# Nine tables looked up by one-hot products instead of ten, the tenth gathered

## The chip, the cores and the metric

The kernel runs on one core of one Trainium2 chip. Times are device microseconds of one execution; the metric is the median of the runs, lower is better. The engines are named as in the profile: PE is TensorE (PEld its weight loads), DVE is VectorE, ACT is ScalarE, POOL is GpSimd, SP is SyncE. The DMA queues of SP, ACT and POOL move data while the engines compute.

## The reference

A tower of a recommendation model over 2048 samples. Each sample has 26 indices, one for each of 26 tables of rows of 128 numbers (tables of 1000, 1250, 12500 and 125000 rows; twelve have 1000), and a dense vector of 128.

```python
e = jnp.stack([tbl_0[ids[:, 0]], ..., tbl_25[ids[:, 25]]], axis=1)   # 26 rows of 128 per sample
T = jnp.concatenate([dense[:, None, :], e], axis=1)                  # 27 vectors
Z = jnp.einsum('bnd,bmd->bnm', T, T)
z = Z[:, iu0, iu1]                                                   # the 351 pairs above the diagonal
h = jnp.concatenate([z, r_dense], axis=1)
h = jnp.maximum(h @ W_top1 + b_top1, 0.0)                            # 479 -> 512
h = jnp.maximum(h @ W_top2 + b_top2, 0.0)                            # 512 -> 256
y = h @ W_top3                                                       # 256 -> 1
```

## The kernel before

The 2048 samples are 16 tiles of 128, and two tiles make a unit (`UNITS` is 8). The buffer `T` holds, for each sample, the 27 vectors in columns. A vector gets there in one of two ways.

**Looked up by products.** `plan` (line 22) picks `ONEHOT` of the tables with 1000 rows. Of each, the rows lie in SBUF as 8 blocks of 125, split into a high and a low part (`lead`, `rest` on DVE, `hi_out` on ACT, once, in the first units). For a unit of 256 samples DVE compares the indices with the 8 block numbers (`compare`, line 464: 8 instructions a table, into one of two `hot` buffers), and PE multiplies each block's two parts with the result (`look`, line 745: 16 matmuls a table). `LOOKS` says which tables share a PSUM bank; ACT copies a bank to `T` (`look_out`).

**Gathered.** Of all other tables POOL fetches 128 rows a tile by an indirect DMA, one instruction a table and tile (`gather`, line 411), into `rows`, which has room for two tiles. PE transposes each table's 128 rows through the identity (`turn`, line 767), and ACT copies them to `T` (`turn_out`). The tables are worked on in rounds, which `plan` makes of runs of neighbouring tables, four at most in one: a round has one wait for its gathers, one PSUM bank and one copy. There are five rounds; the last one has the dense vector too. Before overwriting a round of `rows`, POOL waits for the transposes of two tiles earlier (`turned`, line 419); PE waits for `rows_landed` ahead of a round (line 770).

The order on each engine is written out by hand. On POOL it is tile by tile and round by round, with nothing else in the stream. On PE a unit from the second on goes: rounds 0 to 4 of its even tile with the look-ups 3 to 5 between them, round 0 of its odd tile, `layer2` of two units before, `products` of the even tile, rounds 1 to 4 of the odd tile with the look-ups 0 to 2 of the next unit and `layer1` of the unit before between them, `products` of the odd tile. `products` makes the pair products by small matmuls, DVE copies them to `gram`, SP sends them through DRAM and back as `pairs` for `layer1`.

At the end (lines 924 to 947) the last tile's rounds alternate with `layer1` of unit 6; behind its round 4 stand the last `layer1` matmuls, `products` of the last tile, `layer2` of unit 6, and then both halves of the last unit's layers. SP queues the loads of the tables, of the dense vectors and of the weights, and the way through DRAM.

Of the kernel before, what the change touches and what calls it, by code (L numbers as in the profile page):

```python
# [11 lines left out]
ACT = mybir.ActivationFunctionType  # L12

P = 128
ONEHOT = 10
RING = 4
MAX_ROUND = 4
LOW_BITS = 12
# [3 lines left out]
def plan(table_rows):  # L22

    nt = len(table_rows)
    least = min(table_rows)
    small = [f for f in range(nt) if table_rows[f] == least]
    first = ONEHOT - 7
    onehot = sorted(small[-7:] + small[:first])
    runs = []
    for n in range(nt + 1):  # L30
        if n - 1 in onehot:
            continue
        if runs and runs[-1][-1] == n - 1 and len(runs[-1]) < MAX_ROUND:
            runs[-1].append(n)
        else:
            runs.append([n])
    return onehot, runs[1:] + runs[:1]
# [26 lines left out]
def dlrm_tower(nc, r_dense, ids, tables, W1, b1, W2, b2, W3, out):  # L64
    B, NT = ids.shape
    D = r_dense.shape[1]
# [5 lines left out]
    UNITS = TILES // 2  # L72
    END = UNITS - 1
    Q = 2 * P
    NJ, NI = 4, P // 4
    F1C, F2C = F1 // P, F2 // P
    PC = -(-PAIRS // P)
    MC = NV // PC
    KP = MC * HALF
    K = ONEHOT  # L80

    LOOKS_FIRST = ((1, 0), (3, 2), (5, 4), (6, 7), (8,), (9,))
    LOOKS = ((0, 2), (4, 6), (7, 8), (9, 1), (3,), (5,))
    WHOLE = (1, 3, 5)
    IDS_PLACE = 7
    onehot, rounds = plan([t.shape[0] for t in tables])
    NR = len(rounds)
# [3 lines left out]
    V = tables[onehot[0]].shape[0]  # L91
    CH = 8
    VP = V // CH
    VP16 = VP // 16 * 16
    assert VP * CH == V and VP <= P and V <= 2048 and D == P and F1C == 4 and F2C == 2 and K % 2 == 0
    assert NV % 2 == 1 and MC * PC == NV and KP <= P and 18 * NV <= 512 and dense_round == NR - 1
    w1_pieces = pair_weight_pieces(NV, HALF, MC)
    STORED = 16 * NJ
# [6 lines left out]
    with ExitStack() as ctx:  # L105
        def sb(name, shape, dt):
            return ctx.enter_context(nc.sbuf_tensor(name, shape, dt))
# [4 lines left out]
        def sem(name):  # L112
            return ctx.enter_context(nc.semaphore(name))
# [4 lines left out]
        hot = sb("hot", [P, 2, CH, Q], F32R)  # L118
# [11 lines left out]
        ids_all = sb("ids_all", [P, TILES, NT], I32)  # L130
        ids_first = sb("ids_first", [P, NT], I32)
        ids_near = sb("ids_near", [P, 2, K, Q], F16)
        ident = sb("ident", [P, P], F32)
        minus_row = sb("minus_row", [P, 1], F32)
# [40 lines left out]
        ids_hot_ready = sem("ids_hot_ready")  # L175
# [3 lines left out]
        ids_relative = sem("ids_relative")  # L179
# [30 lines left out]
        def looks(u):  # L210
            return LOOKS if u else LOOKS_FIRST

        looked_first = [k for g in LOOKS_FIRST for k in g]
        looked = [k for g in LOOKS for k in g]

# [4 lines left out]
        def split_count(k):  # L220

            return looked.index(k) + 1
# [18 lines left out]
        order = list(START)  # L241
# [1 line left out]
            order += first_half(u) + second_half(u)  # L243
        order += [("turn", END, 1, r) for r in range(NR)]
        use_of = {key: i for i, key in enumerate(order)}
        assert NR == 5 and K == 10 and len(use_of) == len(order) == UNITS * (len(LOOKS) + 2 * NR)

        def bank_of(key):
            return use_of[key] % RING
# [1 line left out]
        def spread_bank(j):  # L251

            return [mlp_ps[:, 1].rearrange("p f q -> p (f q)"), gram_ps[:, 0], gram_ps[:, 1],
                    mlp_ps[:, 0].rearrange("p f q -> p (f q)"), look_ps[:, 3]][j]
# [51 lines left out]
        def _(sp):  # L306
            def load_raw(k):
                if k not in WHOLE and in_turn.index(k) >= 3:
                    sp.wait_ge(lo_ready, in_turn.index(k) - 2)
                src = tables[onehot[k]].rearrange("(p c) d -> p c d", c=CH)  # L310
                sp.dma_start(raw[k][0:VP16], src[0:VP16]).then_inc(raw_landed[k], 16)
                sp.dma_start(raw[k][VP16:VP], src[VP16:VP]).then_inc(raw_landed[k], 16)

            def load_dense(u, l):
                t = 2 * u + l
                if u > 0:
                    sp.wait_ge(turned, NR * (t - 1))
                sp.dma_start(rows[:, l, place[0], :], dense_v[:, t, :]).then_inc(dense_landed[l], 16)

            def load_ids_near(u):  # L320
                if u >= 2:
                    sp.wait_ge(hot_ready, K * (u - 1))
                sp.dma_start(ids_near[:, u % 2], ids_rows[u:u + 1].rearrange("u k q -> u (k q)")
                             .to_broadcast([P, K * Q])).then_inc(ids_near_landed[u % 2], 16)
# [51 lines left out]
            load_raw(8)  # L376
            sp.wait_ge(ids_rows_stored, 16)
            load_ids_near(1)
            load_raw(9)
            load_dense(0, 1)  # L380
            load_pair_weights(2)
            for u in range(END):
# [51 lines left out]
        def _(dve):  # L434
# [13 lines left out]
            def rest(k):  # L448

                i = split_count(k) - 1  # L450
                dve.wait_ge(top_ready, i + 1)
                if k in WHOLE:
                    dve.wait_ge(hi_ready, i + 1)

                for c in range(0, CH, 2):
                    minus = nc.vector.tensor_tensor(tab_lo[:VP, k, c:c + 2], raw[k][:VP, c:c + 2],  # L456
                                                    top[2 if k in WHOLE else i % 2][:VP, c:c + 2], ALU.subtract)
                minus.then_inc(lo_ready, 1)
# [5 lines left out]
            def compare(u, at):  # L464

                k = (looked if u else looked_first)[at]
                if u == 0:
                    dve.wait_ge(ids_relative, k // 2 * 2 + 2)
                else:
                    dve.wait_ge(ids_relative, K * (u + 1))  # L470
                if K * u + at >= 2:
                    dve.wait_ge(hot_looked, K * u + at - 1)
                for c in range(CH):
                    eq = nc.vector.tensor_scalar(hot[:VP, at % 2, c], ids_near[:VP, u % 2, k], float(c), None,  # L474
                                                 ALU.is_equal)
                eq.then_inc(hot_ready, 1)

# [48 lines left out]
            dve.wait_ge(ids_landed, 16)  # L526
            ids_hot_v = ids_hot[:, 0:K * TILES].rearrange("p (t k) -> p t k", k=K)
            nc.vector.tensor_copy(ids_hot_v[:, :, 0:1], ids_all[:, :, onehot[0]:onehot[0] + 1]).then_inc(ids_hot_ready, 1)
            nc.vector.tensor_copy(ids_hot_v[:, :, 1:3], ids_all[:, :, onehot[1]:onehot[2] + 1]).then_inc(ids_hot_ready, 1)
            nc.vector.tensor_copy(ids_hot_v[:, :, 3:], ids_all[:, :, onehot[3]:onehot[-1] + 1]).then_inc(ids_hot_ready, 1)  # L530

            compare(0, 0)
            split(looked_first[1])
# [15 lines left out]
            for u in range(END):  # L549
                gram_out(u, 0)  # L550
                for at in range(2, 6):
                    compare(u + 1, at)
                if u > 1:
                    y_out(u - 2)
                if u == 0:
                    dense_out(u, 1)
                    lead(WHOLE[0])
                    compare(u + 1, 6)
                    rest(WHOLE[0])
                else:  # L560
                    compare(u + 1, 6)
                    compare(u + 1, 7)
                    dense_out(u, 1)
                gram_out(u, 1)
                if u == 0:
                    lead(WHOLE[1])
                    compare(u + 1, 7)
                    rest(WHOLE[1])
                compare(u + 1, 8)
                if u == 0:  # L570
                    lead(WHOLE[2])
                compare(u + 1, 9)
                if u == 0:
                    rest(WHOLE[2])
                if u + 2 < UNITS:
                    compare(u + 2, 0)
                dense_out(u + 1, 0)
                if u + 2 < UNITS:
                    compare(u + 2, 1)
# [9 lines left out]
        def _(act):  # L589
            def hi_out(k):  # L590
                i = split_count(k) - 1
                act.wait_ge(top_ready, i + 1)
                nc.scalar.copy(tab_hi[:VP, k], top[2 if k in WHOLE else i % 2][:VP]).then_inc(hi_ready, 1)

            def spread_out(j):
                act.wait_ge(ids_spread, j + 1)
                nc.scalar.activation(ids_near[:VP, 0, 2 * j:2 * j + 2], spread_bank(j)[:VP].rearrange(
                    "p (k q) -> p k q", k=2), ACT.Identity, bias=minus_row[:VP]).then_inc(ids_relative, 2)

            def make_relative(u):  # L600
                act.wait_ge(ids_near_landed[u % 2], 16 * ((u + 1) // 2))
# [61 lines left out]
            act.wait_ge(ids_turned, 1)  # L663
            nc.scalar.copy(ids_t[:, 0:Q], mlp_ps[0:K, 0, 0]).then_inc(ids_t_ready, 1)
            act.wait_ge(minus_row_ready, 1)
            for j in range(K // 2):
                spread_out(j)
            hi_out(0)
            look_out(0, 0)
# [1 line left out]
            for g in range(4):  # L671
                cnt = min(2, UNITS - 1 - 2 * g)
# [11 lines left out]
            hi_out(8)  # L684
            look_out(0, 3)
            turn_out(0, 0, 2)
            hi_out(9)
            look_out(0, 4)
            turn_out(0, 0, 3)
            turn_out(0, 0, 4)  # L690
# [47 lines left out]
        def _(pe):  # L738
# [129 lines left out]
            for k in range(K):  # L868
                mm = pe.matmul(spread_bank(k // 2)[:, k % 2 * Q:(k % 2 + 1) * Q], ident_half[:, k], ids_t[:, 0:Q],
                               start=True, stop=True)  # L870
                if k % 2 == 1:
                    mm.then_inc(ids_spread, 1)
            look(0, 0)
            pe.wait_ge(ids_relative, K)
            for t in range(2, TILES):
                g, at = (t // 2 - 1) // 2, (t - 2) % 4
# [93 lines left out]
```

## Time and profile before

| | |
|---|---|
| median of 3 runs | 361.11 us (361.08 to 362.06) |
| the profiled execution | 361.37 us |
| its span | 359.6 us (359.56) |
| PE, busy share | 95% |
| POOL, busy share | 71% |
| DVE, busy share | 62% |
| ACT, busy share | 48% |
| mean granted TensorE clock | 0.995 |

The span runs from the first to the last instruction of the profiled execution; what lies outside it is launch and end. A busy share counts only the time in which an engine executes: the time that an engine spends in issuing the next instruction is idle time in the profile and is put down to "issue". The chain that ended last goes back from the last instruction, at each step to what released it.

### The profile page before, as it was taken

The numbers are of one execution on the slowest core, as the hardware profiler recorded it, in microseconds if no ns is written. First come the engines' busy times: TensorE is split into PE (matmuls) and PEld (weight loads), VectorE is DVE, ScalarE is ACT, GpSimd is POOL, SyncE is SP. The second block draws the span as 40 slices with busy tenths as digits, with TensorE's granted clock in tenths as the row PEclk, the third lists the DMA queues.
The fourth block names the chain that finished last, engine by engine and source line by source line (L and its number), as shares of the span: only waits on it lengthen the run. The fifth ranks groups of instructions, "written<-read, shape, count | busy, mean of one in ns | idle before, by whom it ended". The sixth has DMA issues, their size and how long they took to land.

```text
span 359.6 us, 9930 instructions
## 1 busy us (share of the span) xinstructions
PE 340.2 (95%) x4044; PEld 318.3 (89%) x4044; DVE 224.5 (62%) x815; ACT 173.2 (48%) x220; POOL 254.5 (71%) x263
## 2 busy tenths in 40 slices
PE   3998699779999999999999999999999999999997
PEld 1897699768989999999989999999989999998896
DVE  3989968886825667384936568383946569344121
ACT  4266836563467325761357424861357423562511
POOL 6777777777777777777777777777777777777100
PEclk9999999989999999999999999999999999999999
DMA  7998241254525521255124621256114411253330
GB/s 194 242 252 238 60 137 54 80 140 116 192 60 129 179 60 46 71 145 161 53 58 115 166 84 52 60 137 173 54 58 103 133 54 53 60 137 99 78 48 17
DMA packets 45879, 39.07 MB, mean 109 GB/s; under 512 B 32931, under 2 KB 39114, under 8 KB 45835
## 3 DMA queue, kind: packets, MB, share of 16 engines
q1 hardware_dynamic: 36014, 21.40, 22.7%
q0 software_dynamic: 8192, 16.79, 17.0%
q8 instruction: 32, 0.52, 0.6%
q10 hardware_dynamic: 1628, 0.25, 0.5%
q14 instruction: 13, 0.10, 0.1%
HBM read 32.40 MB, written 6.02 MB: 107 GB/s over the span
## 4 chain that ended last, share of the span: by engine, by line
PE 82%; DVE 12%; issue 2%; DMA 2%; ACT 1%; SPq 1%; DVEq 0%
PE look_ps L763 33%; PE gram_ps L790 15%; PE mlp_ps L810 13%; DVE hot L474 8%; PE look_ps L773 7%; PE mlp_ps L820 7%; PE look_ps L754 3%; DVE tab_lo L456 2%; DMA w<-in_tbl_dram 2%; PE look_ps L831 1%; DVE mlp_ps L445 1%; PE look_ps L853 1%; ACT T L625 1%; DVE gram L445 1%; PE gram_ps L831 0%
## 5 line engine op out<-in xcount | busy, mean ns | idle before, releaser
L425 POOL DMA_INDIRECT rows<-in_tbl_dram,ids_all x240 | 236.5, 985 | 73.1 <-issue 71.0
L474 DVE TENSOR_SCALAR hot<-ids_near 125x256 fp32r<-125x256 f16 x640 | 148.0, 302 | 42.7 <-PE look_ps L763 36.9
L763 PE MATMUL look_ps<-hot,tab_hi 125*128 125x256 f32 x616 | 155.1, 291 | 7.9 <-DVE hot L474 5.4
L763 PE MATMUL look_ps<-hot,tab_lo 125*128 125x256 f32 x616 | 150.8, 284 | 0.0
L763 PEld LDWEIGHTS look_ps<-hot,tab_hi 125*128 125x128 f32 x616 | 118.2, 192 | 10.6 <-issue 4.3
L763 PEld LDWEIGHTS look_ps<-hot,tab_lo 125*128 125x128 f32 x616 | 118.5, 192 | 0.1
L625 ACT COPY T<-look_ps 128x384 f32<-128x384 f32 (+1 forms) x80 | 84.1, 1100 | 54.6 <-PE look_ps L773 54.6
L617 ACT COPY T<-look_ps 128x512 f32<-128x512 f32 x32 | 38.7, 1208 | 78.8 <-PE look_ps L763 78.8
L497 DVE COPY gram<-gram_ps 128x486 f32<-128x486 f32 (+1 forms) x64 | 38.6, 607 | 39.0 <-PE gram_ps L790 31.7
L790 PEld LDWEIGHTS gram_ps<-T 128*54 128x54 f32 x2048 | 53.5, 130 | 8.1 <-issue 4.3
L790 PE MATMUL gram_ps<-T 128*54 128x54 f32 x2048 | 55.8, 214 | 2.7 <-DVE gram L497 1.7
L773 PE MATMUL look_ps<-ident,rows 128*128 128x128 f32 x272 | 41.4, 277 | 0.0
L810 PE MATMUL mlp_ps<-pairs,w 117*128 117x256 f32 x168 | 41.0, 379 | 0.0
L773 PEld LDWEIGHTS look_ps<-ident,rows 128*128 128x128 f32 x272 | 31.5, 141 | 2.4
L810 PEld LDWEIGHTS mlp_ps<-pairs,w 117*128 117x128 f32 x168 | 30.1, 190 | 3.3
L487 DVE COPY dense<-T 128x128 f32<-128x128 f32 x16 | 5.2, 322 | 36.4 <-ACT T L625 36.4
L640 ACT ACTIVATE h<-mlp_ps,bias 128x128 f32<-128x128 f32 x56 | 16.1, 377 | 20.9 <-PE mlp_ps L810 20.9
L820 PE MATMUL mlp_ps<-w,h 128*128 128x256 f32 x112 | 25.4, 380 | 0.0
L820 PEld LDWEIGHTS mlp_ps<-w,h 128*128 128x128 f32 x112 | 20.7, 190 | 2.6
L425 POOL DMA_INDIRECT rows<-in_tbl_dram,ids_first x16 | 17.3, 1082 | 5.7 <-issue 4.6
L602 ACT ACTIVATE ids_near<-ids_near,minus_row 125x2560 f16<-125x2560 f16 x7 | 17.1, 2438 | 0.4 <-DMA ids_near<-ids_rows 0.4
L810 PE MATMUL mlp_ps<-dense,w 128*128 128x256 f32 x56 | 16.7, 379 | 0.0
(74 smaller groups left out, 139.3 us busy)
## 6 DMA issues: line engine op xcount, KB each, us to landing
dots<-gram SPq DMA_DIRECT2D x28, 182.2 KB
ids_near<-ids_rows SPq DMA_DIRECT2D x7, 640.0 KB
rows<-in_tbl_dram,ids_all POOLq DMA_INDIRECT x240, 2.5
T<-in_tbl_dram SPq DMA_DIRECT2D x5, 448.0 KB
pairs<-dots SPq DMA_DIRECT2D x14, 117.0 KB
rows<-in_r_dense_dram SPq DMA_DIRECT2D x16, 64.0 KB
gram<-in_tbl_dram SPq DMA_DIRECT2D x2, 448.0 KB
pairs<-dots SPq DMA_DIRECT2D x7, 104.0 KB
```

Source lines behind the costliest of these rows:

```text
L425: pool.indirect_dma_start(rows[:, t % 2, place[n], :], None, tables[n - 1], bass.IndirectOffsetOnAxis(ap=index[:, n - 1:n].bitcast(U32), a ...
L474: eq = nc.vector.tensor_scalar(hot[:VP, at % 2, c], ids_near[:VP, u % 2, k], float(c), None, ALU.is_equal)
L497: nc.vector.tensor_copy(gram[:, :, :, l * NI + first:l * NI + end], gram_ps[:, b % 2, 0:2 * (end - first) * NV] .rearrange("p (i s n) -> p ...
L602: nc.scalar.activation(ids_near[:VP, u % 2], ids_near[:VP, u % 2], ACT.Identity, bias=minus_row[:VP]).then_inc(ids_relative, K)
L617: nc.scalar.copy(T_unit(u)[:, :, :, n0:n1 + 1:n1 - n0].rearrange("p l q n -> p n l q"), src.rearrange("p (n l q) -> p n l q", n=2, l=2)).t ...
L625: nc.scalar.copy(T_tile(u, l)[:, :, n:n + cnt].rearrange("p q n -> p n q"), look_ps[:, bank_of(("turn", u, l, r)), 0:cnt * P].rearrange("p ...
L640: relu = nc.scalar.activation(by_sample[:, g], by_pair[:, g], ACT.Relu, bias=bias1[:, f:f + 1])
L763: mm = pe.matmul(dst, w[:VP, k, c], hot[:VP, slot, c], start=(c == 0 and half == 0), stop=(c == CH - 1 and half == 1))
L773: mm = pe.transpose(look_ps[:, bank, i * P:(i + 1) * P], rows[:, l, place[n], :], ident[:])
L790: mm = pe.matmul(gram_ps[64 * g:64 * g + 2 * NV, b % 2, at:at + 2 * NV], src[:, g, i], src[:, g, i], start=True, stop=True)
L810: mm = pe.matmul(mlp_ps[:, f * 2 // F1C, f % 2], w1[:kk, c, f * P:(f + 1) * P], rhs, start=(c == 0), stop=(c == PC))
L820: mm = pe.matmul(mlp_ps[:, 0, l], h1[:, c, l * P:(l + 1) * P], w2[:, c], start=(c == 0), stop=(c == F1C - 1))
```

## The change

`ONEHOT` goes from 10 to 9: `plan` now leaves table 7 to the gathers, 17 of a tile and not 16. The rounds had 3, 4, 4, 3 and 2 gathers and have 3, 4, 4, 4 and 2. The groups of look-ups keep their number, six a unit; tables 9 and 1 shared one, and table 1 (in the new numbering) has it alone. The other edits follow from an odd number of tables: which `hot` buffer a compare takes, how many indices the last spread of the first unit handles, and which columns the copies of the indices take. One load, one split and one `hi_out` of a table at the start are gone.

```diff
-ONEHOT = 10
+ONEHOT = 9
...
-    LOOKS_FIRST = ((1, 0), (3, 2), (5, 4), (6, 7), (8,), (9,))
-    LOOKS = ((0, 2), (4, 6), (7, 8), (9, 1), (3,), (5,))
+    LOOKS_FIRST = ((1, 0), (3, 2), (5, 4), (6,), (7,), (8,))
+    LOOKS = ((0, 2), (4, 6), (7, 8), (1,), (3,), (5,))
...
             load_ids_near(1)
-            load_raw(9)
             load_dense(0, 1)
...
                 if u == 0:
-                    dve.wait_ge(ids_relative, k // 2 * 2 + 2)
+                    dve.wait_ge(ids_relative, min(k // 2 * 2 + 2, K))
...
-                    eq = nc.vector.tensor_scalar(hot[:VP, at % 2, c], ids_near[:VP, u % 2, k], float(c), None,
+                    eq = nc.vector.tensor_scalar(hot[:VP, (K * u + at) % 2, c], ids_near[:VP, u % 2, k], float(c), None,
                                                  ALU.is_equal)
...
-                compare(u + 1, 8)
                 if u == 0:
                     lead(WHOLE[2])
-                compare(u + 1, 9)
+                compare(u + 1, 8)
...
-            for j in range(K // 2):
+            for j in range((K + 1) // 2):
                 spread_out(j)
...
-            hi_out(9)
             look_out(0, 4)
```

The order on POOL, the gathers of the last tile from its round 2 on (a tile's round begins where the row waits for `turned`; `tbl_12` is the table of column 12). Before:

```order
L425 DMA rows<-in_tbl_12_dram,ids_all 128x128 [waits turned]
L425 DMA rows<-in_tbl_13_dram,ids_all 128x128
L425 DMA rows<-in_tbl_14_dram,ids_all 128x128
L425 DMA rows<-in_tbl_15_dram,ids_all 128x128
L425 DMA rows<-in_tbl_16_dram,ids_all 128x128 [waits turned]
L425 DMA rows<-in_tbl_17_dram,ids_all 128x128
L425 DMA rows<-in_tbl_18_dram,ids_all 128x128
L425 DMA rows<-in_tbl_0_dram,ids_all 128x128 [waits turned]
L425 DMA rows<-in_tbl_1_dram,ids_all 128x128
```

The order on POOL at the same place, now:

```order
L424 DMA rows<-in_tbl_11_dram,ids_all 128x128 [waits turned]
L424 DMA rows<-in_tbl_12_dram,ids_all 128x128
L424 DMA rows<-in_tbl_13_dram,ids_all 128x128
L424 DMA rows<-in_tbl_14_dram,ids_all 128x128
L424 DMA rows<-in_tbl_15_dram,ids_all 128x128 [waits turned]
L424 DMA rows<-in_tbl_16_dram,ids_all 128x128
L424 DMA rows<-in_tbl_17_dram,ids_all 128x128
L424 DMA rows<-in_tbl_18_dram,ids_all 128x128
L424 DMA rows<-in_tbl_0_dram,ids_all 128x128 [waits turned]
L424 DMA rows<-in_tbl_1_dram,ids_all 128x128
```

Table 7 has come in ahead, each table from 8 to 18 has moved one place back, and round 3 has four gathers in place of three; nothing else is in the stream.

The order on PE, rounds 2 and 3 of a unit's even tile and the start of the look-up behind them (`rows_landed0_3` is the landing of the even tile's round 3, `look_free` a free PSUM bank). Before:

```order
L773 MATMUL look_ps<-ident,rows 128x128 [waits look_free,rows_landed0_2]
L773 MATMUL look_ps<-ident,rows 128x128 x3
L773 MATMUL look_ps<-ident,rows 128x128 [waits look_free,rows_landed0_3]
L773 MATMUL look_ps<-ident,rows 128x128 x2
L763 MATMUL look_ps<-hot,tab_hi 128x256 [waits hot_ready,look_free]
```

The order on PE at the same place, now:

```order
L771 MATMUL look_ps<-ident,rows 128x128 [waits look_free,rows_landed0_2]
L771 MATMUL look_ps<-ident,rows 128x128 x3
L771 MATMUL look_ps<-ident,rows 128x128 [waits look_free,rows_landed0_3]
L771 MATMUL look_ps<-ident,rows 128x128 x3
L761 MATMUL look_ps<-hot,tab_hi 128x256 [waits hot_ready,look_free]
```

Round 3 has one transpose more, and nothing stands between the two rounds, before or now. Lines of the changed kernel are one or two lower than before.

## Rows read from the trace of the kernel before

**Rows 1.** The page, busy time: us, share of the span, instructions; then its chain.

```profile
PE 340.2 (95%) x4044; PEld 318.3 (89%) x4044; DVE 224.5 (62%) x815; ACT 173.2 (48%) x220; POOL 254.5 (71%) x263
...
PE 82%; DVE 12%; issue 2%; DMA 2%; ACT 1%; SPq 1%; DVEq 0%
```

**Rows 2.** Instructions by line: busy us, mean ns of one, idle before and its releasers.

```profile
L425 POOL DMA_INDIRECT rows<-in_tbl_dram,ids_all x240 | 236.5, 985 | 73.1 <-issue 71.0 <-PE look_ps L773 2.1
...
L474 DVE TENSOR_SCALAR hot<-ids_near 125x256 fp32r<-125x256 f16 x640 | 148.0, 302 | 42.7 <-PE look_ps L763 36.9 <-ACT ids_near L597 2.8 <-PE look_ps L754 1.2
```

**Rows 3.** POOL in order of time: start, duration, instruction, idle before it.

```profile
2.64 1.10 POOL L425 DMA_INDIRECT rows<-in_tbl_dram,ids_first  x1 [1.08 <-DMA ids_first<-in_ids_dram]
...
68.97 1.02 POOL L425 DMA_INDIRECT rows<-in_tbl_dram,ids_all  x1 [0.30 <-issue]
...
124.14 0.94 POOL L425 DMA_INDIRECT rows<-in_tbl_dram,ids_all  x1 [0.30 <-issue]
...
129.13 1.03 POOL L425 DMA_INDIRECT rows<-in_tbl_dram,ids_all  x1 [0.30 <-issue]
...
134.29 1.03 POOL L425 DMA_INDIRECT rows<-in_tbl_dram,ids_all  x1 [0.30 <-issue]
135.62 1.02 POOL L425 DMA_INDIRECT rows<-in_tbl_dram,ids_all  x1 [0.30 <-issue]
...
150.93 0.95 POOL L425 DMA_INDIRECT rows<-in_tbl_dram,ids_all  x1 [0.30 <-PE look_ps L773]
...
191.77 0.94 POOL L425 DMA_INDIRECT rows<-in_tbl_dram,ids_all  x1 [0.30 <-PE look_ps L773]
...
333.18 0.94 POOL L425 DMA_INDIRECT rows<-in_tbl_dram,ids_all  x1 [0.30 <-issue]
```

**Rows 4.** The gathers' line from 120 us on: what ended POOL's idle time, landing.

```profile
  issue: 50.0, 164
  PE look_ps L773: 1.5, 5
...
DMA to landing us min/median/max: 2.4/2.5/3.6
```

**Rows 5.** The chain that ended last: start us, us, what.

```profile
77.41 3.21 PE look_ps L763 x16
...
149.94 0.91 PE look_ps L773 x7
...
155.46 1.92 PE look_ps L763 x16
...
159.62 0.33 PE look_ps L773 x3
159.95 3.46 PE mlp_ps L820 x16
...
200.78 3.46 PE mlp_ps L820 x16
...
337.59 0.34 PE look_ps L773 x3
```

**Rows 6.** DVE in order of time, two pieces beside the gathers of rows 3.

```profile
124.17 0.61 DVE L497 COPY gram<-gram_ps 128x432 f32<-128x432 f32 x1 [0.23 <-PE gram_ps L790]
...
132.87 3.89 DVE L474 TENSOR_SCALAR hot<-ids_near 125x256 fp32r<-125x256 f16 x16 [0.54 <-PE look_ps L763]
```

**Rows 7.** One microsecond: busy us of each engine, granted clock (PEclk), DMA share, GB/s.

```profile
79.00:80.00 1.00, 1.00 (x7) 1.00 (x7) 0.28 (x2) 0.00 (x0) 0.72 (x1) 0.50 0.21 61
```

**Rows 8.** PE in order of time, the look-up behind a wait.

```profile
77.41 0.35 PE L763 MATMUL look_ps<-hot,tab_hi 125*128 125x256 f32 x1 [1.95 <-DVE tab_lo L456]
```

More of the change, by code:

```diff
@@ L94, in dlrm_tower @@
     VP16 = VP // 16 * 16
-    assert VP * CH == V and VP <= P and V <= 2048 and D == P and F1C == 4 and F2C == 2 and K % 2 == 0
+    assert VP * CH == V and VP <= P and V <= 2048 and D == P and F1C == 4 and F2C == 2
     assert NV % 2 == 1 and MC * PC == NV and KP <= P and 18 * NV <= 512 and dense_round == NR - 1
@@ L245, in dlrm_tower @@
         use_of = {key: i for i, key in enumerate(order)}
-        assert NR == 5 and K == 10 and len(use_of) == len(order) == UNITS * (len(LOOKS) + 2 * NR)
+        assert NR == 5 and K == 9 and len(use_of) == len(order) == UNITS * (len(LOOKS) + 2 * NR)
         def bank_of(key):
@@ L528, in _ @@
             nc.vector.tensor_copy(ids_hot_v[:, :, 0:1], ids_all[:, :, onehot[0]:onehot[0] + 1]).then_inc(ids_hot_ready, 1)
-            nc.vector.tensor_copy(ids_hot_v[:, :, 1:3], ids_all[:, :, onehot[1]:onehot[2] + 1]).then_inc(ids_hot_ready, 1)
-            nc.vector.tensor_copy(ids_hot_v[:, :, 3:], ids_all[:, :, onehot[3]:onehot[-1] + 1]).then_inc(ids_hot_ready, 1)
+            nc.vector.tensor_copy(ids_hot_v[:, :, 1:2], ids_all[:, :, onehot[1]:onehot[1] + 1]).then_inc(ids_hot_ready, 1)
+            nc.vector.tensor_copy(ids_hot_v[:, :, 2:], ids_all[:, :, onehot[2]:onehot[-1] + 1]).then_inc(ids_hot_ready, 1)
             compare(0, 0)
@@ L595, in spread_out @@
             def spread_out(j):
+                cnt = min(2, K - 2 * j)
                 act.wait_ge(ids_spread, j + 1)
-                nc.scalar.activation(ids_near[:VP, 0, 2 * j:2 * j + 2], spread_bank(j)[:VP].rearrange(
-                    "p (k q) -> p k q", k=2), ACT.Identity, bias=minus_row[:VP]).then_inc(ids_relative, 2)
+                nc.scalar.activation(ids_near[:VP, 0, 2 * j:2 * j + cnt], spread_bank(j)[:VP, 0:cnt * Q].rearrange(
+                    "p (k q) -> p k q", k=cnt), ACT.Identity, bias=minus_row[:VP]).then_inc(ids_relative, cnt)
             def make_relative(u):
@@ L870, in _ @@
                                start=True, stop=True)
-                if k % 2 == 1:
+                if k % 2 == 1 or k == K - 1:
                     mm.then_inc(ids_spread, 1)
```

## The prediction

> **What bounds the kernel now.** I read the page first [rows 1]: TensorE (PE) is busy 95% of the span and holds 82% of the chain that ended last, so it looks like a kernel bound by PE alone. GpSimd (POOL) reads 71%, but that number hides something. The gathers by line [rows 2] show 985 ns busy each and 73.1 us of idle time ahead of the 240, of which 71.0 us is "issue" and only 2.1 us a wait for PE. So the third view is POOL in order of time [rows 3]: the first gather starts at 2.64, the last (the 256th) at 333.18, and what lies between two of them is either 1.25 us (the four from 124.14 to 129.13 take 4.99) or 1.33 us (134.29 to 135.62). In 330.54 us it issues 255 times after the first, 1.296 us each on average, and rests nowhere. 71% busy is an engine at its limit, because 0.30 us of every gather's period is not counted as work.
>
> Fourth, the slack between the two. From 120 us on a gather lands 2.4 to 3.6 us after its issue, 2.5 in the median [rows 4]. Tile 7's first gather starts at 150.93 [rows 3], the third of its round 0 two periods later at 153.4; it lands near 155.9, and PE turns that round from 159.62, behind the look-up that ends there [rows 5]: 3.7 us of slack, and I found none smaller among the tiles 4 to 15. Both engines need the same time for a unit: PE goes from layer two of one unit at 159.95 to that of the next at 200.78, 40.83 us [rows 5]; POOL's 32 gathers from tile 7's first to tile 9's take 191.77 - 150.93 = 40.84 [rows 3]. POOL is 3.7 us ahead of PE, and neither gains on the other.
>
> **The change part by part.** PE loses one table's product in each of 8 units: 16 matmuls, 1.92 us in the chain [rows 5], 8 x 1.92 = 15.4 us. It gains one transpose for each of 16 tiles at 0.33 / 3 = 0.11 us [rows 5], 1.8 us. Net 13.6 us less, of a unit 40.83 - 1.92 + 0.22 = 39.1 us.
>
> VectorE loses 64 of 640 compares (148.0 us for all [rows 2]) and one split of a table. ScalarE loses one cast, writes half as much for the group that held tables 1 and 9, and a 512-wide instead of a 384-wide copy in round 3. SP loses one table load. These I cost at nothing as work: ScalarE and VectorE have 52% and 38% of the span free [rows 1], and what hides them is POOL's stream. Were that cover gone they would be worth at most the 13.6 us of PE with which they are in step. The wider copy of round 3 could reach the end of the kernel, but round 4 lands two gathers, 2.5 us, behind it, and ScalarE has that time: nothing.
>
> POOL gains 16 gathers, 256 to 272. This is the term that decides. The floor of the period is 4.99 / 4 = 1.2475 us. Before, 255 x 1.2475 = 318.1, so 330.54 has 12.4 us above the floor: 6.45 in the first 48 gathers, which end at 68.97 [rows 3] (66.33 - 59.88), and 5.98 in the other 207, 0.029 us each. The longer ones lie beside VectorE's compares: at 134.29 and 135.62 a run of 16 compares is under way and they take 1.03 and 1.02; at 124.14 there is a copy from PSUM and it takes 0.94 [rows 3, 6]. At 0.08 us each, 5.98 us is some 75 longer ones of 207. After, there are 72 compares beside 34 gathers where there were 80 beside 32, a factor of 0.85. So: 271 x 1.2475 = 338.1; start 6.0 (a split fewer); then 223 x 0.029 x 0.85 = 5.5; first start 2.64. The last gather starts at 352.2 in place of 333.18, 19.0 us later. The bounds of this: without any contention behind the start 346.7, with the old rate of it 353.2, with every gather at 1.33 363.1.
>
> The Trainium skill, GPSIMD Engine Reference, § 8 Key points, says that GpSimd shares its SBUF interfaces with VectorE and is held up by VectorE's instructions in two-port modes or with two SBUF inputs. The pairs of rows just named agree (1.03 against 0.94), and by it the relief could be up to all of the 5.5 us, the sum 373; I keep the factor from the counts, as it stands.
>
> Before, POOL's stream ended unseen; now it lies on the path. PE, 1.7 us a unit faster, meets a POOL that needs 34 x 1.2475 + 0.8 = 43.3 us a unit: 4.2 us of waiting in each, and the slack of 3.7 us is used up before tile 5 is turned (5 gathers more by then, 6.4 us). From there PE follows POOL. Where it will wait follows from the rounds: from round 0 of an even tile to that of the odd one PE needs 159.62 - 149.94 = 9.7 us now [rows 5], 7.8 after, so from there to the next even tile 31.3 of the 39.1; POOL needs 21.6 for that tile, and PE comes 9.6 us late; it wins 4.8 us back at round 1 and 2.7 at round 2 (a look-up lies between); from round 2 to round 3 it has only 4 transposes (0.44 us) while 4 gathers take 5.1, and waits some 2.6 us there, and 1.6 us at round 0 of the odd tile.
>
> The end: the last gather starts at 352.2, lands at 354.7, PE takes it at 354.8 (0.1 us for the hand-over is my choice). From the same place before, 337.59 [rows 5], to the end of the span (359.56) the chain is 22.0 us of copies, products, layer two and the last unit's layers, nearly all PE, in the same written order after. It can't be moved ahead of the wait, because the program puts layer two of the unit before and the first half of the last unit behind the products. The span: 354.8 + 22.0 = 376.8, against 359.56. The profiled execution took 361.37 with that span, 1.81 more: 378.6; the median of the runs shown is 361.11, 0.26 below it, so **378.4 us**, 17.3 us or 4.8% slower.
>
> **Rivals.**
> *Half clock at the end.* Waiting PE loses its clock in the trace of before: it waited 1.95 us until 77.41 [rows 8], soon after which the granted clock stood at 0.50 (1.2 GHz) [rows 7], and the 16 matmuls from 77.41 took 3.21 us instead of 1.92 [rows 5]. After, PE waits about 1.6 us at round 3 and 1.2 us at round 4 of the last tile with little work in between. One such spell among the 22.0 us of the end costs 1.3 us by that row, two of them 2.6: 379.7 to 381.0. Against it: each of the two waits is shorter than that one. In the units before the last, the 4.2 us of waiting swallow it.
> The Trainium skill, TensorE: Matmul & The Clock Gate, § HAM oscillation, says that waits between bursts of matmuls throttle the clock again and again; by that rule the granted clock dips in most units, and the end differs by 1.3 to 2.6 us.
>
> *The gathers stay hidden (faster).* If POOL is today paced by PE rather than by itself, it has room, and PE's 13.6 us come through: 347.5 us. For it: equal periods, 40.83 and 40.8, and 5 waits put down to PE [rows 4]. Against it: those 5 make 1.5 us, 0.3 each, as much as the 50.0 / 164 us of issue ahead of all others [rows 4]; and the rows of tile 7 that PE turned at 159.62 are overwritten from 191.77 on, 32 us later [rows 3, 5]. It decides at the period: no slower than today needs a last start at 334.9, (334.9 - 2.64) / 271 = 1.226 us, and 347.5 needs 1.176; the shortest period in the trace is 1.2475, with which alone the end is 366 us.
>
> *Gathers collide more.* PE's waits stretch the compares along POOL's stream; with every gather at 1.33 us the last starts at 363.1 and the time is 389. Against it: fewer compares, and only some 75 of 207 are longer now.
>
> **How the numbers follow.** Forecast (POOL paces, the end at full clock): 0.78, with 376 to 381 as its own range (from half of the contention that I count to its old rate, and up to 1.1 us more of landing). Half clock at the end: 0.14. More collisions, or a landing later than 3.6 us: 0.04. Hidden gathers: 0.04, of which 0.03 faster. The range 375 to 383 leaves out most of the last two and the far end of the relief. A measurement here can tell about 0.3% from no change: faster 0.03, same 0.01, slower 0.96.
>
> **What would show it.** POOL: 272 gathers without a wait for PE, the last starting at 351 to 354, periods again 1.25 and 1.33, about 11 of 34 the longer one. PE: waits for the gathers' landing at its transposes, some 4 us a unit, longest at round 3 of even tiles; busy share near 85%; the chain goes through POOL and no longer through PE alone. From the last transpose to the end 22 us. The mean granted clock falls below 0.995. Wrong if POOL waits for PE, if periods under 1.24 us appear, or if PE is still busy without gaps.

## The result and the profile after

The changed kernel takes 378.28 us in the median of 10 runs (376.86 to 379.21); the kernel before 361.97 us (10 runs). The ratio is 1.0443, with a 95% interval of 1.0418 to 1.0467: 4.4% slower. The profiled execution took 378.36 us, its span is 376.6 us, the mean granted clock 0.973 (0.995 before).

The page of the changed kernel, busy time (us, share of the span, instructions) and the engines of the chain that ended last:

```profile
PE 335.8 (89%) x3931; PEld 311.3 (83%) x3931; DVE 208.7 (55%) x746; ACT 172.6 (46%) x219; POOL 268.2 (71%) x279
...
POOL 39%; PE 32%; issue 13%; DMA 7%; ACT 4%; DVE 3%; POOLq 0%; SPq 0%; DVEq 0%; ACTq 0%
```

Beside [rows 1], PE has gone from 95% to 89%, and the chain from 82% PE to 39% POOL plus 13% issue, most of it POOL's own. The PE that is left in the chain is partly the start and the end of the kernel, and partly stretches that the chain enters where a pause of POOL is put down to PE. There are 8 such pauses, 0.30 us each like nearly all the others (71.33 below is one), so POOL was not held up in them. POOL's busy share is 71% in both. An engine with the same share ended unseen before and sets the time now, so the share alone says nothing about whether an engine is at its limit.

POOL of the changed kernel in order of time (start, duration, instruction, idle before it):

```profile
2.77 1.10 POOL L424 DMA_INDIRECT rows<-in_tbl_dram,ids_first  x1 [1.22 <-DMA ids_first<-in_ids_dram]
...
71.33 0.95 POOL L424 DMA_INDIRECT rows<-in_tbl_dram,ids_all  x1 [0.30 <-PE look_ps L771]
...
128.83 0.94 POOL L424 DMA_INDIRECT rows<-in_tbl_dram,ids_all  x1 [0.30 <-issue]
...
133.82 1.02 POOL L424 DMA_INDIRECT rows<-in_tbl_dram,ids_all  x1 [0.30 <-issue]
135.15 1.03 POOL L424 DMA_INDIRECT rows<-in_tbl_dram,ids_all  x1 [0.30 <-issue]
136.48 0.94 POOL L424 DMA_INDIRECT rows<-in_tbl_dram,ids_all  x1 [0.30 <-issue]
...
351.85 0.94 POOL L424 DMA_INDIRECT rows<-in_tbl_dram,ids_all  x1 [0.30 <-issue]
```

The answer to [rows 3]: the same 1.33 us from 133.82 to 135.15 and the same 0.30 us ahead of every gather, 272 of them instead of 256, and the last starts at 351.85 instead of 333.18. These 18.7 us are more than the span's 17.0: before, PE came to the last gather 1.9 us after it had landed (337.59 - 333.18 - 2.5, [rows 3 to 5]), and now it takes it at once, while the end behind it is 0.2 us longer.

PE of the changed kernel in order of time: all places from 240 us on at which it waits ahead of a transpose.

```profile
245.04 0.66 PE L771 MATMUL look_ps<-ident,rows 128*128 128x128 f32 x4 [2.71 <-DMA rows<-in_tbl_dram,ids_all]
...
250.27 0.55 PE L771 MATMUL look_ps<-ident,rows 128*128 128x128 f32 x3 [0.39 <-DMA rows<-in_tbl_dram,ids_all]
...
288.26 1.11 PE L771 MATMUL look_ps<-ident,rows 128*128 128x128 f32 x4 [3.19 <-DMA rows<-in_tbl_dram,ids_all]
...
331.84 0.65 PE L771 MATMUL look_ps<-ident,rows 128*128 128x128 f32 x4 [2.73 <-DMA rows<-in_tbl_dram,ids_all]
...
352.34 0.66 PE L771 MATMUL look_ps<-ident,rows 128*128 128x128 f32 x4 [0.75 <-DMA rows<-in_tbl_dram,ids_all]
...
354.37 0.52 PE L771 MATMUL look_ps<-ident,rows 128*128 128x128 f32 x3 [0.50 <-issue]
```

The four-transpose waits at 245.04, 288.26 and 331.84 stand 43.2 and 43.6 us apart: one in each unit, at round 3 of its even tile. 43.4 us is POOL's time for 34 gathers (34 of the 220 periods from 71.33 to 351.85).

The chain of the changed kernel around one of these waits, and at the end (start us, us, what):

```profile
284.61 3.61 DMA rows<-in_tbl_dram,ids_all
288.26 1.11 PE look_ps L771 x4
289.38 2.97 PE look_ps L761 x16
292.35 0.33 PE look_ps L771 x3
292.68 1.91 PE look_ps L761 x16
...
354.37 0.53 PE look_ps L771 x3
354.92 0.93 ACT T L624
355.89 3.49 PE gram_ps L788 x128
359.38 3.65 PE mlp_ps L818 x16
363.03 3.57 PE look_ps L829 x32
366.61 1.73 PE look_ps L851 x8
```

The gather lands, PE transposes at once, and the 16 matmuls behind it take 2.97 us where the next 16 take 1.91. Windows of the changed kernel behind two of the waits and at the end (busy us of PE, PEld, DVE, ACT, POOL with counts, then the granted clock, DMA share, GB/s) say why:

```profile
246.00:247.00 1.00, 1.00 (x11) 1.00 (x10) 0.00 (x0) 0.94 (x1) 0.69 (x2) 1.00 0.78 201
...
289.00:290.00 1.00, 1.00 (x6) 1.00 (x5) 0.00 (x0) 0.59 (x1) 0.69 (x2) 0.50 0.78 197
290.00:291.00 1.00, 1.00 (x7) 1.00 (x6) 0.00 (x0) 0.59 (x1) 0.70 (x2) 0.50 0.39 99
...
338.00:377.00 39.00, 34.73 (x422) 30.77 (x420) 9.52 (x24) 10.41 (x22) 11.34 (x12) 1.00 0.26 55
```

Behind the wait that ends at 288.26 the granted clock stands at 0.50 (1.2 GHz) from 289 to 291; behind the one that ends at 245.04 it stayed at 1.00. In the last 39 us it is 1.00 throughout, and from the last transpose at 354.37 the end takes 376.6 - 354.37 = 22.2 us, against 22.0 from 337.59 before [rows 5].

### The profile page after: what moved, and what is told of

Its sections match the earlier page's. It is cut to its first block, busy times and chain, and to the rows that moved or that the text cites. A ratio compares the mean times of both kernels' runs of the same rounds, so it can differ in the third digit from the quotient of the medians.

```text
span 376.6 us, 9636 instructions
## 1 busy us (share of the span) xinstructions
PE 335.8 (89%) x3931; PEld 311.3 (83%) x3931; DVE 208.7 (55%) x746; ACT 172.6 (46%) x219; POOL 268.2 (71%) x279
## 4 chain that ended last, share of the span: by engine, by line
POOL 39%; PE 32%; issue 13%; DMA 7%; ACT 4%; DVE 3%; POOLq 0%; SPq 0%; DVEq 0%; ACTq 0%
POOL rows L424 39%; PE look_ps L761 11%; PE gram_ps L788 6%; PE mlp_ps L808 4%; PE look_ps L771 4%; DMA rows<-in_tbl_dram,ids_all 3%; PE mlp_ps L818 3%; DVE hot L473 2%; DMA ids_rows<-rows 2%; DMA ids_near<-ids_rows 2%; ACT T L624 2%; PE look_ps L752 1%; PE look_ps L829 1%; PE look_ps L851 1%; DMA ids_all<-in_ids_dram 1%
## 5 line engine op out<-in xcount | busy, mean ns | idle before, releaser
L424 POOL DMA_INDIRECT rows<-in_tbl_dram,ids_all x255 | 248.8, 976 | 77.7 <-issue 75.3
L473 DVE TENSOR_SCALAR hot<-ids_near 125x256 fp32r<-125x256 f16 x576 | 134.2, 304 | 62.6 <-PE look_ps L761 54.4
L761 PE MATMUL look_ps<-hot,tab_hi 125*128 125x256 f32 x552 | 144.8, 300 | 3.2 <-DVE hot L473 2.0
L761 PE MATMUL look_ps<-hot,tab_lo 125*128 125x256 f32 x552 | 140.1, 291 | 0.0
L624 ACT COPY T<-look_ps 128x512 f32<-128x512 f32 (+1 forms) x80 | 88.4, 1135 | 78.2 <-PE look_ps L771 78.1
L761 PEld LDWEIGHTS look_ps<-hot,tab_hi 125*128 125x128 f32 x552 | 110.1, 199 | 5.6 <-issue 3.4
L761 PEld LDWEIGHTS look_ps<-hot,tab_lo 125*128 125x128 f32 x552 | 110.2, 200 | 0.1
L771 PE MATMUL look_ps<-ident,rows 128*128 128x128 f32 x288 | 46.9, 288 | 26.2 <-DMA rows<-in_tbl_dram,ids_all 23.2
L771 PEld LDWEIGHTS look_ps<-ident,rows 128*128 128x128 f32 x288 | 34.1, 146 | 31.7 <-DMA rows<-in_tbl_dram,ids_all 25.8
L616 ACT COPY T<-look_ps 128x512 f32<-128x512 f32 x24 | 28.9, 1206 | 62.3 <-PE look_ps L761 62.3
L612 ACT COPY T<-look_ps 128x256 f32<-128x256 f32 x24 | 16.3, 678 | 18.9 <-PE look_ps L761 18.2
```

What stands on the lines that cost most here:

```text
L424: pool.indirect_dma_start(rows[:, t % 2, place[n], :], None, tables[n - 1], bass.IndirectOffsetOnAxis(ap=index[:, n - 1:n].bitcast(U32), a ...
L473: eq = nc.vector.tensor_scalar(hot[:VP, (K * u + at) % 2, c], ids_near[:VP, u % 2, k], float(c), None, ALU.is_equal)
L612: nc.scalar.copy(T_unit(u)[:, :, :, n0], src[:, 0:Q].rearrange("p (l q) -> p l q", l=2)).then_inc(look_free, 1)
L616: nc.scalar.copy(T_unit(u)[:, :, :, n0:n1 + 1:n1 - n0].rearrange("p l q n -> p n l q"), src.rearrange("p (n l q) -> p n l q", n=2, l=2)).t ...
L624: nc.scalar.copy(T_tile(u, l)[:, :, n:n + cnt].rearrange("p q n -> p n q"), look_ps[:, bank_of(("turn", u, l, r)), 0:cnt * P].rearrange("p ...
L761: mm = pe.matmul(dst, w[:VP, k, c], hot[:VP, slot, c], start=(c == 0 and half == 0), stop=(c == CH - 1 and half == 1))
```

## The experiments

All of them were timed beside the kernel before, the first four in one session (362.20 us), the last two in another (363.06); the ratios are to that time.

**One gather fewer, PE unchanged.** From the changed kernel:

```diff
+SPARED = 8
...
-                        if n == 0:
+                        if n == 0 or n == SPARED:
                             continue
...
+            for l in range(2):
+                sp.dma_start(rows[:, l, place[SPARED], :], tables[SPARED - 1][0:P, :]).then_inc(spared_landed[l], 16)
```

> The changed kernel without POOL's 17th gather of each tile: table 7's place in both row buffers is loaded once, at the start, by a plain transfer from SP, so this table's vectors are those of fixed rows; everything on PE, DVE and ACT stays. Theory (POOL's stream of gathers paces): 256 gathers instead of 272, so the last one starts near 332, and PE, with 39.1 us a unit, is the bound again: 347.5 us (345 to 351), POOL 3 to 15 us behind nothing. Rival (the loss comes from the look-ups' new groups, from the wider round 3 or from the half clock that they bring): still above 370. Rival (both paces nearly equal once PE is shorter, POOL still paces): last start at 332 plus 26.3 is 358 us.

Measured: 358.3 us, ratio 0.9892 (0.9864 to 0.992). POOL in order of time in this kernel, its last gather:

```profile
331.74 0.95 POOL L428 DMA_INDIRECT rows<-in_tbl_dram,ids_all  x1 [0.30 <-issue]
```

What PE's transposes waited for in this kernel (us in total, times, longest):

```profile
PE look_ps L777 <- DMA rows<-in_tbl_dram,ids_all: 4.5, 5, 1.3
```

Taking 16 gathers away gives 378.3 - 358.3 = 20.0 us back, with the new look-up groups, the wide round 3 and the shorter PE all in place. The loss is the gathers'. But the 347.5 us that I expected did not come; the second rival's 358 did. PE still waits for gathers, with 16 a tile. The last one starts at 331.74, only 1.4 us earlier than at [rows 3], though PE has 13.6 us less to do by the sum: POOL runs at its own pace and was not led by PE. So even without the tenth gather PE's relief could have brought only some 4 us, down to where POOL's stream of 256 ends.

**The kernel before with one gather more.**

```diff
+                    if r == 3:
+                        if t > 0:
+                            pool.wait_ge(extra_landed, 16 * t)
+                        pool.indirect_dma_start(
+                            extra[:], None, tables[7],
+                            bass.IndirectOffsetOnAxis(ap=index[:, 7:8].bitcast(U32), axis=0),
+                        ).then_inc(extra_landed, 16)
...
+                if r == 3:
+                    pe.wait_ge(extra_landed, 16 * (2 * u + l + 1))
```

> The kernel before with one more gather a tile in round 3 (128 rows of one table into a buffer that nobody reads); ten tables looked up as before. Theory (POOL's stream paces): 272 gathers beside ten tables' compares, 2.64 + 338.1 + 6.4 + 223 x 0.029 = 353.6 for the last start, 379.9 us (378 to 382), although PE has all of its 40.83 us a unit. Rival (the change's loss lies in its new order on PE and DVE, a gather more is hidden): 361 to 363 us.

Measured: 380.94 us, ratio 1.0512 (1.048 to 1.0544). POOL in order of time in this kernel, its last gather:

```profile
354.18 0.94 POOL L427 DMA_INDIRECT rows<-in_tbl_dram,ids_all  x1 [0.30 <-issue]
```

One of its early gathers:

```profile
73.48 2.15 POOL L427 DMA_INDIRECT rows<-in_tbl_dram,ids_all  x1 [0.30 <-issue]
```

And one in the kernel before, among its first 48:

```profile
60.49 1.93 POOL L425 DMA_INDIRECT rows<-in_tbl_dram,ids_all  x1 [0.30 <-issue]
```

Ten tables looked up as before, one gather more a tile: all of the loss is there and 2.7 us more. The last gather starts 2.3 us later than in the changed kernel. Of this 0.8 us has come up by the 52nd gather (72.15 against 71.33), and 1.2 lies in the one gather at 73.48, so little is left for the tenth table's compares in the later units. Each of the three kernels with ten tables has one such gather of 1.9 to 2.2 us, none of the five with nine has; why, no run shows. Together with the first experiment, where the change's order on PE and DVE stood and the loss was gone, this shows that this order costs nothing.

**Fewer compares beside the gathers.** From the changed kernel:

```diff
-                for c in range(CH):
+                for c in range(CH if u < 2 else 1):
```

> The changed kernel with one of the eight compares of a table from unit 2 on (the other blocks of the buffer keep what the units 0 and 1 wrote, so the look-ups of the later units use old selections); all waits and increments stay. Theory (compares make the gathers beside them 0.08 us longer): nearly all gathers behind the start at 1.2475 us, last start 5 us earlier, near 347, time 373.3 us (372.5 to 374.5). Rival (the longer gathers come from something else, as the DMA traffic): last start stays near 351.9, time 378.3 us.

Measured: 373.27 us, ratio 1.0302 (1.0273 to 1.0331). The gathers by line (busy us, mean ns of one, idle before) in this kernel:

```profile
L424 POOL DMA_INDIRECT rows<-in_tbl_dram,ids_all x255 | 243.2, 954 | 77.7 <-issue 76.8 <-PE look_ps L771 0.9
```

The same line in the changed kernel:

```profile
L424 POOL DMA_INDIRECT rows<-in_tbl_dram,ids_all x255 | 248.8, 976 | 77.7 <-issue 75.3 <-PE look_ps L771 2.4
```

The idle time is the same to the tenth, the gathers themselves are 5.6 us shorter, and the time falls by 5.0 us. From the 53rd gather on, 66 of 220 took over 0.99 us in the changed kernel, and 2 of 220 here. The compares of DVE make the gathers beside them longer; the rival (DMA traffic) falls, since the edit leaves that traffic as it was.

**Half the rows in a gather.** From the changed kernel:

```diff
+                some = P if t < 2 else P // 2
...
-                            rows[:, t % 2, place[n], :], None, tables[n - 1],
-                            bass.IndirectOffsetOnAxis(ap=index[:, n - 1:n].bitcast(U32), axis=0),
+                            rows[0:some, t % 2, place[n], :], None, tables[n - 1],
+                            bass.IndirectOffsetOnAxis(ap=index[0:some, n - 1:n].bitcast(U32), axis=0),
```

> The changed kernel with gathers of 64 rows instead of 128 from tile 2 on (half of the rows of the later tiles keep what tiles 0 and 1 wrote); the number of gathers stays 272. It asks what a gather's 0.94 us are paid for. If by row: 0.47 + 0.30 = 0.77 us a period behind tile 1, POOL runs ahead until it waits for PE's transposes, PE is the bound, 347 us (345 to 351). If by instruction: no change, 378.3 us. In between (a fixed part and a part by row): POOL paces as long as a period is above 1.15 us; at 1.1 us or less the time is the 347 us of PE.

Measured: 366.71 us, ratio 1.0122 (1.0094 to 1.015). The gathers from 120 us on (duration ns min/median/max, first and last start) in this kernel:

```profile
L425 POOL DMA_INDIRECT rows<-in_tbl_dram,ids_all x181: 893/903/997, 119.8 to 340.2; - x181
```

The same in the changed kernel:

```profile
L424 POOL DMA_INDIRECT rows<-in_tbl_dram,ids_all x183: 941/947/1076, 119.8 to 351.8; - x183
```

Neither the 347 nor the 378 us, but the case between, close to the price by instruction: 64 rows fewer save 0.048 us of 0.941. With 0.30 us of issue a period is 1.2 us for half the rows. Across the whole kernel this moves the last start to 340.2, and POOL still sets the time.

**Two gathers fewer.** The first experiment with the vectors of tables 7 and 9 both loaded once:

```diff
-SPARED = 8
+SPARED = (8, 10)
```

> The changed kernel with 15 gathers a tile: the places of table 7 and table 9 are loaded once, at the start, by plain transfers from SP, so these two tables' vectors are those of fixed rows; everything on PE, DVE and ACT stays. With 16 gathers a tile POOL still set the end (358.3 us). Theory (POOL paces with 16, PE's own floor lies lower): 240 gathers, last start near 311, PE is the bound at last and shows what the product of one table was worth to it, 13.6 us: 347.5 us (346 to 351), POOL now waits for PE's transposes or ends 10 us and more ahead. Rival (PE's floor is higher than the sum says, 358.3 was PE's own time): 356 to 358.5 us.

Measured: 348.53 us, ratio 0.9615 (0.9572 to 0.9658). The page of this kernel, busy time and chain:

```profile
PE 327.1 (95%) x3931; PEld 304.7 (88%) x3931; DVE 210.4 (61%) x746; ACT 171.5 (50%) x219; POOL 237.8 (69%) x247
...
PE 80%; DVE 8%; DMA 4%; ACT 4%; issue 2%; SPq 0%; DVEq 0%; ACTq 0%
```

POOL in order of time in this kernel, its last gather:

```profile
311.77 0.94 POOL L429 DMA_INDIRECT rows<-in_tbl_dram,ids_all  x1 [0.30 <-issue]
```

PE in the chain of this kernel, layer two of one unit and of the next:

```profile
270.26 3.46 PE mlp_ps L825 x16
...
309.46 3.46 PE mlp_ps L825 x16
```

Of the kernels with nine tables, only here is PE the bound, 95% busy and 80% of the chain, and the time is 1 us from the 347.5. A unit takes PE 39.2 us, as summed, against 40.83 at [rows 5], and the time is 14.5 us below the 363.06 of the kernel before, where the sum for one table's product less was 13.6. With 16 or 17 gathers a tile this cannot be seen.

**The kernel before with fewer compares.** The same edit as in the third experiment, made to the kernel before.

> The kernel before (ten tables) with one of the eight compares of a table from unit 2 on, so the later look-ups use old selections. POOL's stream then ends some 5 us earlier (last start near 327 to 328). Theory (before the change PE sets the time, POOL follows 1.7 us behind it and unseen): no more than PE's own waits for compares go, 359 to 362 us. Rival (before the change POOL already set the time): 355 to 357 us.

Measured: 359.57 us, ratio 0.9902 (0.9867 to 0.9937). POOL in order of time in this kernel, its last gather:

```profile
328.32 0.95 POOL L425 DMA_INDIRECT rows<-in_tbl_dram,ids_all  x1 [0.30 <-issue]
```

PE in its chain, layer two of one unit and of the next:

```profile
160.59 3.46 PE mlp_ps L820 x16
...
200.96 3.46 PE mlp_ps L820 x16
```

POOL's stream ends 4.9 us earlier than at [rows 3] and the time stays within the 359 to 362 us of a kernel that PE paces. The 3.5 us below the kernel before of the same chip (363.06) are more than the waits for compares that I had in mind. The trace shows where they lie: a unit takes PE 40.37 us, 0.46 less than the 40.83 at [rows 5], in a trace of another session. Before, PE waited some 0.2 us a unit for compares (0.9 us in the four from 159 to 324), and here not at all; the other half is not separated.

Taken together, from the last gather's start to the end of the span:

| kernel | gathers | last start | span | between |
|---|---|---|---|---|
| changed | 272 | 351.85 | 376.6 | 24.8 |
| one gather fewer | 256 | 331.74 | 356.6 | 24.9 |
| before, one more | 272 | 354.18 | 379.1 | 24.9 |
| fewer compares | 272 | 346.32 | 371.5 | 25.2 |
| half the rows | 272 | 340.2 | 365.1 | 24.9 |
| before | 256 | 333.18 | 359.6 | 26.4 |
| before, fewer compares | 256 | 328.32 | 358.3 | 30.0 |
| two gathers fewer | 240 | 311.77 | 345.9 | 34.1 |

Five kernels whose last starts lie 22 us apart end 24.8 to 25.2 us behind it: POOL sets their time. The other three end later behind it: PE sets theirs, and the kernel before stands 1.6 us from the border. That is why a mixture, the tenth table gathered in one or two tiles alone, was not tried: each such tile takes 0.85 us from PE (half of 1.7) and adds 1.25 to POOL, so it could win less than 1 us, about what can be told here.

## Why the prediction was right, and where it was off

**POOL's stream sets the end.** Right: the last gather started at 351.85 against 352.2, and the two experiments with a gather more and a gather fewer move the time with the count alone. The two terms above the floor were both off and in part cancelled, which is luck. The start: 51 gathers, to 71.33, came 4.9 us above the floor (68.56 - 51 x 1.2475), not 6.0: the 6.45 of before held the one gather of 1.93 us at 60.49, 1.0 us longer than 0.94, which did not come again. The rest came 6.1 (280.52 - 220 x 1.2475), not 5.5. The first start was at 2.77, not 2.64.

**The gathers beside compares.** The mechanism is shown by the third experiment: the last start moved by 5.5 us. The Trainium skill, GPSIMD Engine Reference, § 8 Key points, says that GpSimd shares its SBUF interfaces with VectorE and contends with VectorE's instructions in two-port modes or with two SBUF inputs. The trace agrees in so far as VectorE's compares lengthen a gather (0.94 us at 128.83 against 1.02 and 1.03 at 133.82 and 135.15, and the 5.6 us of the third experiment); no run here tells in which mode the compares ran. What missed is my factor of 0.85 for one table's compares fewer: 6.07 us for 220 gathers is 0.0276 each, against 0.0289 before, a factor of 0.96.

**The end of 22.0 us.** Right, 22.2 us measured, and the hand-over with it: issue at 351.85, transpose at 354.37, 2.5 us.

**Where PE waits.** Half right. Round 3 of the even tile is the place, with 2.7 to 3.2 us against my 2.6. The 1.6 us at round 0 of the odd tile did not show: from 240 us on PE waits 0.39 us there in one unit (250.27) and not at all in the others. Behind 288.26 the chain shows what filled it: the look-up ran at the lower clock, 2.97 us instead of 1.91, so PE spent much of the second wait as longer matmuls. Behind 245.04 the clock stayed up, and there the landing differed: from the start of a round's last gather to the transpose it took 3.8 us at round 3 (241.21 to 245.04) and 2.7 at round 0 (247.57 to 250.27), where I had 2.6 for both. Matmuls at the lower clock also raise PE's busy share, 89% and not near the 85% that I had: with the same 3931 instructions PE is busy for 335.8 us here, at a mean granted clock of 0.973, and for 327.1 with two gathers fewer, at 0.995.

**Half clock at the end.** This rival did not come. The clock fell behind the waits within two of the last three units (those that end at 288.26 and 331.84), and there POOL's stream covered it, as argued; at the last two waits, 0.75 and 0.50 us and not the 1.6 and 1.2 that I had, it stayed up. The Trainium skill, TensorE: Matmul & The Clock Gate, § HAM oscillation, says that waits between bursts of matmuls throttle the clock again and again. The trace agrees for these two units (0.50 from 289 to 291, behind a wait of 3.19 us); behind the wait of 2.71 us at 245.04 the clock stayed at 1.00. The dips within the units did not lengthen the kernel, since POOL, which set the pace, made no longer pause.

**The gathers stay hidden.** This rival was priced on PE alone, 347.5 us, and that price was off: with every gather of the change free POOL's old 256 would have ended the kernel at 358.3. The floor on that side was POOL's, 3.9 us below the 362.2 of before. The slack of 3.7 us in the prediction is near that figure by chance: it was read at round 0 of the odd tiles and called the smallest, but at the last gather the prediction's own rows give 337.59 - 333.18 - 2.5 = 1.9 us. The sum did not go by the 3.7, so the forecast did not suffer from it.

**The range.** It held; the time is 0.1 us from the forecast, closer than its terms deserve, and the runs alone lie 2.4 us apart.

## What to carry to other kernels

An engine that issues without a pause is at its limit whatever its busy share says: divide first start to last start by the count, and look at what stands between two instructions. Before moving work from a bound engine to another one, ask for the slack of the second in microseconds at its narrowest place; here it was 1.9 us, at the last gather, and the move asked for 20. Where two engines need the same time for a unit, a gain on one of them is worth at most what lies between them.

## What the runs showed of the hardware

A gather's price is nearly all per instruction: 128 rows took 941 ns and 64 rows 893, so 0.75 ns a row (48 / 64) and, drawn on in a line, 845 ns without any, an estimate from these two sizes; 0.30 us of issue comes on top. I had left open that half the rows cost half.

The period keeps to 1.25 us, or some 1.33 beside compares, over hundreds of gathers. The two engines' equal times for a unit before (40.83 and 40.84 us) were no coupling: with PE made shorter POOL's 256 gathers took 328.9 us from first start to last, against 330.5 before (2.85 is the first start there), and in the last two experiments a unit takes the two different times, PE 39.2 and POOL 38.4 us with two gathers fewer, PE 40.37 and POOL 40.0 with fewer compares in the kernel before.
